# Value products and output projection in groups of four heads instead of two, in a two-layer attention kernel

**Profiler page.** How to read it: one execution, slowest core, us unless ns; L and a number is a source line. 1 busy time by engine, 2 the same in 40 slices (tenths; PEclk the granted TensorE clock), 3 DMA queues, 4 the chain that set the end, 5 groups by cost and what they waited for, 6 DMA issues and landing times.

```text
span 1222.3 us, 26125 instructions
## 1 busy us (share of the span) xinstructions
PE 1115.6 (91%) x9264; PEld 904.3 (74%) x9264; DVE 759.0 (62%) x1891; ACT 818.8 (67%) x2635; POOL 519.1 (42%) x563
## 2 busy tenths in 40 slices
PE   2989998998989999898989989899998989999887
PEld 1768877887768787787768867687876877787655
DVE  7677586656675566756666566765667557564432
ACT  2667874866677666866768667775767767785633
POOL 4434452544444344534444354444435444443421
PEclk9989998999999999998999999999999999999775
DMA  9020000000000000000000000000000000000000
GB/s 274 5 75 3 2 1 5 1 7 1 1 5 6 7 1 5 1 13 1 2 5 2 12 1 1 5 7 7 1 5 2 7 1 2 1 2 6 1 6 6
DMA packets 12775, 15.15 MB, mean 12 GB/s; under 512 B 3141, under 2 KB 11081, under 8 KB 12649
## 3 DMA queue, kind: packets, MB, share of 16 engines
q10 hardware_dynamic: 4064, 8.36, 2.2%
q1 hardware_dynamic: 8584, 5.13, 1.5%
HBM read 12.18 MB, written 1.31 MB: 11 GB/s over the span
## 4 chain that ended last, share of the span: by engine, by line
PE 71%; ACT 13%; DVE 10%; issue 5%; DMA 0%; ACTq 0%; POOL 0%; DVEq 0%
PE o_bank L993 13%; PE s_bank L950 12%; PE t_bank L965 11%; PE pa L903 10%; ACT prob L499 7%; PE y_bank L1011 6%; PE pb L903 5%; DVE nmax L651 3%; PE pa L911 3%; ACT pT L513 3%; PE pb L1077 2%; PE pb L911 2%; PE pa L1089 1%; DVE x_st L716 1%; DVE x_lo L712 1%
## 5 line engine op out<-in xcount | busy, mean ns | idle before, releaser
L414 POOL TENSOR_TENSOR prob<-prob,rinv 128x512 f32<-128x512 f32 (+2 forms) x448 | 431.1, 983 | 660.1 <-DVE rinv L659 660.1
L499 ACT ACTIVATE prob<-s_bank,nmax 128x256 f32<-128x256 f32 (+2 forms) x832 | 384.4, 473 | 278.9 <-DVE nmax L651 247.4
L651 DVE TENSOR_REDUCE nmax<-s_bank 128x2 f32<-128x512 f32 (+1 forms) x384 | 246.7, 684 | 145.8 <-PE s_bank L950 144.0
L965 PE MATMUL t_bank<-ident,prob 128*128 128x128 f32 (+2 forms) x1664 | 228.4, 281 | 0.0
L513 ACT ACTIVATE pT<-t_bank 128x512 f32<-128x512 f32 (+1 forms) x384 | 193.6, 567 | 28.3 <-PE t_bank L965 27.4
L965 PEld LDWEIGHTS t_bank<-ident,prob 128*128 128x128 f32 (+2 forms) x1664 | 195.6, 146 | 10.5 <-issue 5.1
L993 PE MATMUL o_bank<-pT,val_buf 128*64 128x256 f32 x1280 | 174.1, 393 | 25.6 <-ACT pT L513 25.3
L499 ACT ACTIVATION_READ_ACCUMULATOR prob<-s_bank,nmax 128x1 f32 (+1 forms) x832 | 169.3, 203 | 0.0
L722 DVE TENSOR_TENSOR qk_lo<-pa,qk_hi 128x512 fp32r<-128x512 f32 x157 | 108.5, 691 | 62.2 <-ACT qk_hi L529 62.2
L659 DVE RECIPROCAL rinv<-rsum 128x2 f32<-128x2 f32 (+1 forms) x448 | 69.7, 161 | 110.4 <-ACT prob L499 107.0
L993 PEld LDWEIGHTS o_bank<-pT,val_buf 128*64 128x64 f32 x1280 | 77.6, 136 | 78.7 <-ACT pT L513 39.5
(11 more groups left out here) (203 smaller groups left out, 1980.4 us busy)
## 6 DMA issues: line engine op xcount, KB each, us to landing
wo<-in_w_o ACTq DMA_DIRECT2D x1, 1600.0 KB, 24.8
xs<-in_x SPq DMA_DIRECT2D x8, 160.0 KB, 2.3
second_buf<-in_w_main ACTq DMA_DIRECT2D x2, 640.0 KB, 4.8
out<-o_sb SPq DMA_DIRECT2D x8, 160.0 KB, 1.9
second_buf<-in_w_ctx ACTq DMA_DIRECT2D x1, 960.0 KB, 16.9
second_buf<-in_w_rem ACTq DMA_DIRECT2D x2, 480.0 KB, 5.7
ctx_in<-in_ctx SPq DMA_DIRECT2D x8, 96.0 KB, 2.0
val_buf<-in_w_main ACTq DMA_DIRECT2D x1, 640.0 KB, 4.3
```

The costliest lines, as they stand in the source:

```text
L414: pool.tensor_tensor(p, p, r, ALU.mult).then_inc(sems["norm_ready"], 1)
L499: last = act.activation(prob[0:min(q, P), i % RING, t * k:t * k + k], s_bank[i % 2][0:min(q, P), t * TOK:t * TOK + k], ACT.Exp, bias=nmax[ ...
L651: dve.tensor_reduce(nmax[:, i % RINGT, :], s_bank[i % 2][:, :].rearrange("p (t k) -> p t k", t=2)[:, :, 0:k], AX.X, ALU.max, negate=True). ...
L965: last = pe.transpose(tb[0:kk, c * q + t * P:c * q + t * P + qq], prob[0:qq, i % RING, t * k + c * P:t * k + c * P + kk], ident[0:qq, 0:qq])
```

**Starting point.**

| what | value |
|---|---|
| time, median of 3 runs | 1223.92 us (1223.6 to 1224.63) |
| the profiled execution | 1224.18 us, its span 1222.3 us |
| TensorE matmuls busy | 1115.6 us, 91% |
| ScalarE, VectorE, GpSimd busy | 818.8, 759.0, 519.1 us |
| mean granted TensorE clock | 0.952 of full speed |
| shares of the chain that ended last | PE 71%, ACT 13%, DVE 10%, issue 5% |
| value products L993 of self and cross, two-head groups | 1280 entries, 174.1 us |
| projection L1011 | 640 entries, 113.7 us |
| copy oT<-o_bank L668, 128x256 | 160 of 418 ns |
| exponentials L499 | 832 of 473 ns |
| copy of pT L513 | 384 of 567 ns |

**Task.**

```python
def cross_attention(x, ctx, wq, wk, wv, wo, bo):      # 20 heads of 64; self attention has ctx = x
    q = jnp.einsum('bne,ef->bnf', x, wq)...           # [B, 20, 256, 64]
    k = jnp.einsum('bme,ef->bmf', ctx, wk)...
    v = jnp.einsum('bme,ef->bmf', ctx, wv)...
    scores = jnp.einsum('bhnd,bhmd->bhnm', q, k) * SCALE
    attn = jax.nn.softmax(scores, axis=-1)
    out = jnp.einsum('bhnm,bhmd->bhnd', attn, v)
    out = out.transpose(0, 2, 1, 3).reshape(B, N, HEADS * DHEAD)
    return jnp.einsum('bnf,fe->bne', out, wo) + bo

x = cross_attention(ln1(x), ln1(x), ...) + x           # self
x = cross_attention(ln2(x), context, ...) + x          # cross
x = geglu_ff(ln3(x), ...) + x
...                                                    # second layer: 8 heads of 20 ("enc"), 4 tokens ("ca")
```

**Patch.** Groups of self and cross attention become four heads, that is, two pairs. TensorE makes the value products of both pairs into the two halves of o_bank in one go, VectorE copies both with one 128x512 copy, and TensorE projects both, in every second slot. In the steady table four entries of cross and enc move so that a fill of values does not land on values still in use.

```diff
--- before.py
+++ after.py
@@ -52,9 +52,9 @@
     "self": ["qk4+0 ln2T-2 res2-2", "qk5+0 ff0-2", "qk6+0 ff1-2", "qk7+0 ff2-2", "qk8+0 ff3-2", "qk9+0 ff4-2",
              "v2_0-1 final-3", "k2_0-1 v2_1-1", "q2_0-1 y2-2", "v2_2-1 x3T-2"],
     "ca": ["k2_1-1 v2_3-1", "q2_1-1 v2_4-1 sum1+0", "q2T-2 keyT-2 var1+0 stats0+1 outres-2", "blocks-2 v2p-2 var0+1"],
-    "cross": ["- - rows0+1", "q2_2-1 ln0T+1 res0+1", "k2_2-1 cq2-2", "q2_3-1 v0+1", "k2_3-1 s2-2",
-              "q2_4-1 cq1T-1 rows1+0 s2exp-2", "k2_4-1 v1+1 res1+0 s2norm-2", "ln1T+0 p2T-2", "qk0+1 c2T-2", "qk1+1 c2w-2"],
-    "enc": ["qk2+1 v2+1", "qk3+1 v3+1 sum2-1", "ctx+0 v4+1 var2-1", "- - rows2-1"],
+    "cross": ["- - rows0+1", "q2_2-1 ln0T+1 res0+1", "k2_2-1 cq2-2", "q2_3-1 s2-2", "k2_3-1 v0+1 s2exp-2",
+              "q2_4-1 cq1T-1 rows1+0 s2norm-2", "k2_4-1 v1+1 res1+0", "ln1T+0 p2T-2", "qk0+1 v2+1", "qk1+1 c2T-2"],
+    "enc": ["qk2+1 c2w-2", "qk3+1 v3+1 sum2-1", "ctx+0 v4+1 var2-1", "- - rows2-1"],
 }
 FIRST = {
     "self": ["qk2+0 v0+0", "qk3+0 v1+0 res0+0", "qk4+0 v2+0", "qk5+0 v3+0 wctx+0", "qk6+0 v4+0 stats0+1",
@@ -127,15 +127,14 @@
 for slot in SLOTS:
     if slot.kind == "none":
         continue
-    size = 2 if slot.kind in ("self", "cross") else 4
     for h in (2 * slot.pair, 2 * slot.pair + 1):
         slot.units.append(len(UNITS))
-        if h % size == 0:
+        if h % 4 == 0:
             GROUPS.append((slot.kind, slot.batch, []))
         UNITS.append((slot.kind, slot.batch, h))
         GROUPS[-1][2].append(slot.units[-1])
         GROUP.append(len(GROUPS) - 1)
-    if size == 2 and slot.pair == 0:
+    if slot.kind in ("self", "cross") and slot.pair == 0:
         Y_ORDER.append((slot.kind, slot.batch))
 
 
@@ -663,9 +662,8 @@
                 h = UNITS[members[0]][2]
                 dve.wait_ge(sems["pv_ready"], g + 1)
                 if kind in ("self", "cross"):
-                    pair = Y_ORDER.index((kind, b)) * PAIRS + h // 2
-                    wait_pos(dve, "wo_done", pair - 1)
-                    dve.tensor_copy(oT[:, pair % 2, :], o_bank[:, 0:TOK]).then_inc(sems["o_ready"], 1)
+                    wait_pos(dve, "wo_done", Y_ORDER.index((kind, b)) * CHUNKS + h // 4)
+                    dve.tensor_copy(oT[:].rearrange("p n t -> p (n t)"), o_bank[:, :]).then_inc(sems["o_ready"], 1)
                 elif kind == "ca":
                     dve.tensor_copy(hs1T[:, h // 4, :], o_bank[:, 0:CTX]).then_inc(sems["o_ready"], 1)
                 else:
@@ -726,7 +724,7 @@
 
                 n = Y_ORDER.index(("self" if k == 1 else "cross", b)) + 1
                 xb = xs[:, b % XRING].rearrange("p t e -> p (t e)")
-                dve.wait_ge(sems["wo_done"], PAIRS * n)
+                dve.wait_ge(sems["wo_done"], CHUNKS * n)
                 dve.wait_ge(sems[f"res_ready{k - 1}"], b + 1)
                 dve.tensor_tensor(xb, y_bank[:, 0:TT * DIM], xb, ALU.add).then_inc(sems["y_taken"], 1)
                 dve.wait_ge(sems["y_taken"], n)
@@ -979,19 +977,24 @@
                     wait_taken(pe, f"v2_{c}", b)
                 elif kind == "enc":
                     wait_taken(pe, "v2p", b)
-                for c in range(2):
-                    kk = min(P, k - c * P)
-                    for i in members:
-                        h = UNITS[i][2]
-                        if kind in ("self", "cross"):
-                            v = val[:, c, h * DH:(h + 1) * DH]
-                            rows_ = slice(DH * (h % 2), DH * (h % 2) + DH)
-                        else:
+                if kind in ("self", "cross"):
+                    for two in (members[0:2], members[2:4]):
+                        for c in range(2):
+                            for i in two:
+                                h = UNITS[i][2]
+                                rows_ = slice(DH * (h % 2), DH * (h % 2) + DH)
+                                cols_ = slice(TOK * (h // 2 % 2), TOK * (h // 2 % 2) + TOK)
+                                last = pe.matmul(o_bank[rows_, cols_], val[:, c, h * DH:(h + 1) * DH], pT[:, i % RINGT, c, :],
+                                                 start=(c == 0), stop=(c == 1), skip_group_check=True)
+                else:
+                    for c in range(2):
+                        kk = min(P, k - c * P)
+                        for i in members:
+                            h = UNITS[i][2]
                             src = x3p if kind == "ca" else v2p
-                            v = src[0:kk, c, h * PADH:(h + 1) * PADH]
                             rows_ = slice(PADH * (h % 4), PADH * (h % 4) + PADH)
-                        last = pe.matmul(o_bank[rows_, 0:q], v, pT[0:kk, i % RINGT, c, 0:q],
-                                         start=(c == 0), stop=(c == 1), skip_group_check=True)
+                            last = pe.matmul(o_bank[rows_, 0:q], src[0:kk, c, h * PADH:(h + 1) * PADH],
+                                             pT[0:kk, i % RINGT, c, 0:q], start=(c == 0), stop=(c == 1), skip_group_check=True)
                 last.then_inc(sems["pv_ready"], 1)
 
             def project(g):
@@ -999,18 +1002,19 @@
                 kind, b, members = GROUPS[g]
                 if kind not in ("self", "cross"):
                     return
-                pair = UNITS[members[0]][2] // 2
+                first = UNITS[members[0]][2] // 2
                 a = 0 if kind == "self" else 1
                 n = Y_ORDER.index((kind, b))
-                if (kind, b, pair) == ("self", 0, 0):
+                if (kind, b, first) == ("self", 0, 0):
                     pe.wait_ge(wo_loaded, 16)
                 pe.wait_ge(sems["o_ready"], g + 1)
-                if pair == 0:
+                if first == 0:
                     wait_pos(pe, "y_taken", n)
-                for t in range(TT):
-                    last = pe.matmul(y_bank[:, t * DIM:(t + 1) * DIM], oT[:, (n * PAIRS + pair) % 2, t * P:(t + 1) * P],
-                                     wo[:, a * PAIRS + pair, :], start=(pair == 0 and t == 0), stop=(pair == PAIRS - 1),
-                                     skip_group_check=True)
+                for pair in (first, first + 1):
+                    for t in range(TT):
+                        last = pe.matmul(y_bank[:, t * DIM:(t + 1) * DIM], oT[:, pair % 2, t * P:(t + 1) * P],
+                                         wo[:, a * PAIRS + pair, :], start=(pair == 0 and t == 0), stop=(pair == PAIRS - 1),
+                                         skip_group_check=True)
                 last.then_inc(sems["wo_done"], 1)
 
             def fill(bank_name, name, b):
```

**Effect.** Change in run time: +3.8%.

The changed kernel took 1270.59 us (median of 4 runs, 1265.73 to 1273.8) against 1223.76 us of the kernel before: slower, ratio 1.038 with a 95% interval of 1.0346 to 1.0415. The profiled execution of the changed kernel was its fastest, 1265.73 us, so the spans differ by 41.6 us where the medians differ by 46.8.

A forecast was written before the change was run, and what follows sets the result against it. The prediction took TensorE as the limit in the steady batches. Added waits of 45 + 21 = 66 us, less 26 us replaced and 12 us saved, gave +28 us: 1250 us, range 1220 to 1280.

The forecast's parts named there:

- TensorE would save about 12 us: Value products on TensorE: one entry and one exit saved per two slots, about 0.15 us x 80 = 12 us.
- a feed-forward heavy slot would wait 1.3 us: TensorE before value products in 16 feed-forward double slots: 1.3 us wait each, gates going through ScalarE first, 21 us together.
- the others, put at 64, would wait 0.7 us: TensorE before value products in 64 double slots: 0.7 us wait each for ScalarE's fill and pT copies, 45 us together.
- The term: TensorE's added waits before value products in double slots: 45 + 21 = 66 us, partly replacing 26.5 us of existing waits.
- the light slot would last as long as scores and exponentials, 3.7 us: Slots without value products and projection: each ends as its exponentials do, after about 3.7 us.
- The sum: Whole kernel: 66 us of waits, less 26 us replaced and 12 us saved, gives +28 us.
- VectorE's work is off the path: VectorE's larger copies: they save it something, but off the path; no size given.
- The other side: Rearranged value fills keep light slots above 3.7 us; 12 us saving and half the present waits show: 1200 us; faster 0.23.

**Why the prediction was right in direction and too small in size.**

The main cause: with two slots' value products and projections in every second slot, the other slot (the light one) becomes so short that it can end with its own exponentials, after 3.7 us. ScalarE takes its instructions in the order in which the kernel gives them, and then still has the light slot's fill (0.6 us), in feed-forward slots a tanh and two gate passes (1.0 us), and two copies of the transposed probabilities (1.1 us) to do when TensorE has made the scores of the next, heavy slot in 0.9 us and wants to start its value products. TensorE waited 53.5 us for these copies, against 26.5 us before. When ScalarE made these copies ahead of the light slot's fill, the time fell from 1270.6 to 1230.8 us (ratio to the kernel before 1.038 to 1.0061) and 0.7 us of this wait were left; the same reordering in the kernel before made it slower, 1258.6 us. When the projections, but for each attention's last, were moved from the heavy slots into the light ones behind them, the kernel took 1235.0 us. The regrouping of two slots' work is thus the cause by two edits of different kinds; the changed fill tables are not (1222.6 us with them alone in groups of two heads, ratio 1.0007), nor is the clock (0.959 in the mean, 0.952 before).

Point by point:

- That TensorE would save about 12 us, one entry and one exit of the value products per pair of slots: right for that term, with luck in the total. A group of four heads took 1.88 us where two groups took 2 x 1.02. The grouped projection, which the forecast left out, saved 0.10 us a pair of slots more, 8 us, and yet the busy time fell by only 12.7 us, from 1115.6 to 1102.9. A likely reason, as an estimate from the timelines: products overlap, and one of the scores counts as busy for 0.28 us where the next starts after 0.12 us. A wait behind it leaves the other 0.16 us to be counted as well, and the 49 more waits for exponentials and for transposed probabilities make 8 us of that. The Trainium skill's page TensorEngine Tiling (Array Packing), section Key Properties, says that changing the tiling mode drains the engine; the trace fits this, as the value products of self and cross attention, which use 64-column tiles between products that don't, cost 1.88 us in a group of four heads and 2 x 1.02 us in two groups. That the drain is what the 0.16 us are, no run shows.
- That a feed-forward heavy slot would wait 1.3 us for the transposed probabilities: right, if a little low. The 14 heavy slots behind gates waited 1.37 to 1.53 us, 20.3 us together, where 21 us in 16 slots were forecast. That the others, put at 64, would wait 0.7 us, 45 us together: too much. The 66 of them waited 0.2 to 0.7 us in the middle batches and 33.2 us together, 0.5 us each. The term was put at 66 us and measured 53.5 us; less the 26.5 us that it replaces, 27 us in place of 40.
- That the light slot would last as long as scores and exponentials, 3.7 us, and cost nothing more: this is the step that failed. Two of the four light slots of cross attention did last 3.73 us and a third 3.9 us, but the first one took 5.4 to 5.6 us, and those of self attention 3.7 to 5.7 us (batches 1 to 5). And the scores' wait for exponentials, which the sum left out, rose from 28.0 to 51.0 us. 10.7 us of it stand in one place, before the scores of the cross slot 3 (slots and batches are counted from 0), in all batches together: there VectorE has the low halves of a layer norm (0.83 and 1.15 us) ahead of the row maxima of the light slot 2, so its exponentials end late. In the kernel before VectorE had the same work there, and the scores of slot 3 did not wait: with value products and projection in slot 2, TensorE had had work meanwhile. Most of the other 12.3 us stand in the first batch, 3.9 us of them before one slot, and in the last two. Part of this wait is only moved from elsewhere (cross slots 1 to 5 together are 1.4 us longer per batch), so it isn't a loss of its full size.
- The sum: 40 - 12 = +28 us forecast; measured in the profiled spans 27.0 + 23.0 - 12.7 and 4.3 us of small waits = +41.6 us, in the medians +46.8 us.
- That VectorE's work is off the path: right. Its larger copies saved 11.5 us of busy time (66.8 to 55.3) and the kernel was slower. It also stood idle for 83.4 us behind the grouped value products, which looks like a cause and is none: with the copy moved behind the reciprocals 14.6 us of this were left, and the kernel took 1289.1 us.
- The other side, that the moved value fills would keep the light slots long enough: they did not; light cross slots with a value fill lasted 3.73 to 3.90 us in the middle batches.

The reason that ScalarE can't simply do the copies when they are ready is its queue. The Trainium skill, page PSUM — Partial Sum Buffer, section Engine vs sequencer instructions, says that the queues of ScalarE and VectorE are strictly first in, first out. The traces agree: with the copies drawn ahead of the fills in the kernel of two-head groups, ScalarE idled 96.0 us in front of them, against 28.3 us, though TensorE makes the fills ahead of the transposes that the copies waited for.

What stays open: how much of the 23 us of added wait for exponentials is a net loss, since the run without the wait for the copies had even more of it (61.2 us) and was only 0.6% above the kernel before. It is not nothing, as that run had lost the waits for the copies and kept the saving, and was still not faster. Both remedies together were not tried.

**What to carry to other kernels.**

Work that an in-order engine does between two dependent stages is also the cover for the slower engines behind it. Before two slots' worth of it is grouped to save overhead (here 0.16 us for the value products of two pairs and 0.10 us for their projection), read from the timeline how far the slot without it then runs ahead of each consumer, the last one in another engine's queue included, and set each time it would wait against the saving. If grouping is wanted all the same, leave a part of the group's work in the light slot, but not the part that a residual sum or another next stage waits for. Here this brought most of the loss back, and neither remedy made the grouping faster than the kernel without it.

**What the runs showed of the hardware.**

When all projections were moved into the slot behind their value products, TensorE had gaps in the enc slots behind the last group of a cross attention, from 793 to 799 us in the batch looked at, and its granted clock fell to 0.50, the 1.2 GHz level, for the work behind (columns: stretch, length, busy time and count of PE, PEld, DVE, ACT, POOL, granted clock, DMA share, GB/s):

```profile
790.00:793.00 3.00, 3.00 (x24) 2.62 (x25) 0.72 (x3) 0.75 (x3) 0.00 (x0) 1.00 0.00 0
793.00:796.00 3.00, 1.32 (x12) 1.08 (x10) 2.16 (x9) 1.86 (x8) 0.57 (x1) 1.00 0.12 33
796.00:799.00 3.00, 1.87 (x16) 1.08 (x20) 2.43 (x7) 1.61 (x7) 2.28 (x3) 0.70 0.01 3
799.00:803.00 4.00, 4.00 (x28) 2.75 (x22) 2.13 (x8) 3.17 (x12) 1.09 (x2) 0.50 0.02 4
```

The engine was busy throughout the last stretch, at the low clock. So the waits there, 1.79 us the longest that the timeline names on TensorE, cost more than their own length; the mean clock of that run was 0.945 against 0.959 of the changed kernel. Such stretches are in the other kernels as well; in the kernel before the granted clock was 0.59 from 774 to 778 us, in the same part of the same batch. In the changed one the clock fell in a cross slot 3 behind a wait of 1.85 us for exponentials:

```profile
593.50:596.87 3.37, 1.52 (x16) 1.28 (x15) 2.09 (x5) 2.00 (x9) 2.04 (x3) 1.00 0.00 0
597.30:600.60 3.30, 2.80 (x20) 1.71 (x18) 1.98 (x3) 2.99 (x12) 0.91 (x1) 0.52 0.00 0
```

That slot lasted 8.10 us, against 6.98 to 7.00 us for the same slot of the four other middle batches, whose clock stayed up and whose waits were as long: some 1.1 us is what the low clock cost there. The waits of 0.5 to 1.4 us for the transposed probabilities, with work on both sides, left the clock at 1.00 in the heavy slots looked at.
